# Moving the magnitude sums of ternary weights between engines and stages of a fused attention and gated feed-forward layer

## What was changed

The 88 blocks of down are summed on ScalarE during gate and up, one in each step, through two new buffers `wfx`. Of the 176 blocks of gate and up, 36 are summed in `P1`, 64 in `P1B` (both on ScalarE) and 76 on VectorE in the attention, 6 in a head. In stage one ScalarE's own queue now carries the loads for the sums, two ahead, and the stores of v. Down's threshold is made in the output projection, from a product of TensorE behind the second of its 32 tiles. The 8-bit tiles' places in `P1B` are spread over all of it.

```diff
-    DEV_AT = {c: s for s, c in enumerate((3, 9, 15, 21, 27, 33, 39, 47))}
-    XQ_AT = {c: s for s, c in enumerate((8, 14, 20, 26, 32, 38, 44, 52))}
+    DEV_AT = {c: s for s, c in enumerate(range(5, 56, 7))}
+    XQ_AT = {c: s for s, c in enumerate(range(9, 60, 7))}
...
-    ABS_1 = {t: (2 * (t - 4), 2 * (t - 4) + 1) for t in range(4, NT)}
-    N_1 = 2 * (NT - 4)
-    ABS_1B = {c: N_1 + c - c // 4 for c in range(64) if c % 4 < 3}
-    N_S = N_1 + 48
+    ABS_1, tile, vs = {}, 0, 0
+    for i, item in enumerate(P1):
+        if item[0] == "T":
+            tile = item[1]
+        else:
+            vs += 1
+            if tile >= 4 and (vs % 2 == 0 or tile == NT - 1):
+                ABS_1[i] = len(ABS_1)
+    N_1 = len(ABS_1)
+    ABS_1B = {c: N_1 + c for c in range(64)}
+    N_S = N_1 + 64
...
-        ABS_V[n] = list(range(a_next, min(a_next + (2 if n % NG >= 4 else 1), len(abs_src))))
+        ABS_V[n] = list(range(a_next, min(a_next + (0, 0, 0, 0, 1, 1, 2, 2)[n % NG], N_G)))
...
     # SyncE, stage one: no loads for sums, no stores of v any more
-            if item[0] == "T" and item[1] in ABS_1:
-                for a in ABS_1[item[1]]:
-                    load_abs(a)
-            if item[0] == "V":
-                if late is not None:
-                    store_v(late)
...
     # SyncE, gate and up
+        def load_abs_d(it):
+            if it >= 2:
+                sp.wait_ge(act.h, at["abs_d", it - 2])
+            at["abs_in_d", it] = s_absD[it % 2].did(sp.dma_start(
+                out=wfx[it % 2][:], in_=dwt_r[:, it * 1024:(it + 1) * 1024]), 16)
...
         for it in range(NCH):
             store_h(it)
+            if it + 2 < NCH:
+                load_abs_d(it + 2)
...
         sp.wait_ge(dve.h, at["hmax", NCH - 1])
+        sp.wait_ge(act.h, at["abs_d", NCH - 1])
         for c in range(6):
             load_h(c)
...
     # TensorE, output projection
+            if it == 1:
+                te.wait_ge(dve.h, at["th_part_d"])
+                at["wsum_d"] = pe.did(te.matmul(d_ps[0][:, 0:1], ones_f[:], wabs_s[:, 1:2], start=True, stop=True))
...
     # VectorE, after the last h
-        at["rsd2"] = scalar1(rsd2[:], rsd2[:], thp[:, 1:2], ALU.mult)
+        v.wait_ge(act.h, at["abs_d", NCH - 1])
+        own()
+        at["th_part_d"] = did(v.reduce_sum(wabs_s[:, 1:2], wabs_d[:], axis=AX.X))
...
         for it in range(4 * NOWN):
+            if it == 4:
+                v.wait_ge(act.h, at["wsum", 1])
+                threshold(1, N_DW)
+                at["rsd2"] = scalar1(rsd2[:], rsd2[:], thp[:, 1:2], ALU.mult)
...
     # ScalarE, stage one
             if i % 4 == 3:
-                at["vst", store] = act.n
+                j, b = V_STORES[store]
+                own()
+                at["vst_out", store] = s_vst[store % 2].did(sc.dma_start(
+                    out=vsc[4 * b:4 * b + 4, :, 4 * j:4 * j + 4, :].rearrange("h p t d -> p h (t d)"),
+                    in_=vst[store % 2].ap().rearrange("p (h e) -> p h e", h=4)), 16)
...
+        def load_abs(a):
+            at["abs_in", a] = s_absS[a % 2].did(sc.dma_start(
+                out=wfp[a % 2][:], in_=gwt_r[:, a * 1024:(a + 1) * 1024]), 16)
...
         def absolute(a):
-            _, col, tgt = abs_src[a]
-            sc.wait_ge(s_abs[a % 2].h, at["abs_in", a])
+            sc.wait_ge(s_absS[a % 2].h, at["abs_in", a])
             at["abs", a] = did(sc.activation(wfp[a % 2][:], wfp[a % 2][:], ACT.Abs,
-                                             accum_out=tgt[:, col:col + 1]))
+                                             accum_out=wabs_g[:, a:a + 1]))
+            if a + 2 < N_S:
+                own()
+                load_abs(a + 2)
...
     # ScalarE, gate and up, at the end of each step
+            sc.wait_ge(s_absD[it % 2].h, at["abs_in_d", it])
+            at["abs_d", it] = did(sc.activation(wfx[it % 2][:], wfx[it % 2][:], ACT.Abs, accum_out=wabs_d[:, it:it + 1]))
...
     # ScalarE, output projection
+            if it == 3:
+                sc.wait_ge(pe.h, at["wsum_d"])
+                at["wsum", 1] = did(sc.copy(wsum[:, 1:2], d_ps[0][:, 0:1]))
```

More of the change, by code:

```diff
@@ L108, in build_nc @@
     s_abs = [sem(f"s_abs{i}") for i in range(4)]
+    s_absS = [sem("s_absS0"), sem("s_absS1")]
+    s_absD = [sem("s_absD0"), sem("s_absD1")]
     s_vst = [sem("s_vst0"), sem("s_vst1")]
@@ L233, in build_nc @@
     hgb = [sb(f"hgb{i}", 512, F32, es_h, "right") for i in range(4)]
-    keep = [sb("keep0", 8 * 256 + 16 * 256, F32, es_h, "right")]
+    wfx = [sb(f"wfx{i}", 1024, F32, es_h, "right") for i in range(2)]
+    keep = [sb("keep0", 16 * 256, F32, es_h, "right")]
     es_pg = ExitStack()
@@ L339, in o_at @@
         return c // 3, (c % 3) * VD
-    abs_src = [(gwt_r, j, wabs_g) for j in range(176)] + [(dwt_r, j, wabs_d) for j in range(88)]
-    ABS_1 = {t: (2 * (t - 4), 2 * (t - 4) + 1) for t in range(4, NT)}
-    N_1 = 2 * (NT - 4)
-    ABS_1B = {c: N_1 + c - c // 4 for c in range(64) if c % 4 < 3}
-    N_S = N_1 + 48
+    N_G, N_D = 176, 88
+    ABS_1, tile, vs = {}, 0, 0
[9 more added lines that the diff above has]
+    N_S = N_1 + 64
     ABS_V = {}
@@ L351, in build_nc @@
     for n in range(14 * NG):
-        ABS_V[n] = list(range(a_next, min(a_next + (2 if n % NG >= 4 else 1), len(abs_src))))
+        ABS_V[n] = list(range(a_next, min(a_next + (0, 0, 0, 0, 1, 1, 2, 2)[n % NG], N_G)))
         a_next += len(ABS_V[n])
-    assert a_next == len(abs_src)
+    assert a_next == N_G and N_D == NPAIR * NOWN
     NPAIRS = 8 * NPAIR
@@ L386, in sync_program @@
         at["x", 1] = s_x[1].did(sp.dma_start(out=xf[1][:], in_=xfull[128:256, :]), 16)
[L388 to L394, removed]
         def load_abs(a):
-            src, col, _ = abs_src[a]
             if a >= N_S + 4:
                 sp.wait_ge(dve.h, at["abs", a - 4])
-            elif a >= N_S:
+            else:
                 sp.wait_ge(act.h, at["abs", N_S - 1])
-            elif a >= 2:
-                sp.wait_ge(act.h, at["abs", a - 2])
-            k = (a - N_S) % 4 if a >= N_S else a % 2
+            k = (a - N_S) % 4
             at["abs_in", a] = s_abs[k].did(sp.dma_start(
-                out=wfp[k][:], in_=src[:, col * 1024:(col + 1) * 1024]), 16)
-        late = None
-        order = {key: i for i, key in enumerate(V_STORES)}
+                out=wfp[k][:], in_=gwt_r[:, a * 1024:(a + 1) * 1024]), 16)
         for item in P1:
@@ L421, in sync_program @@
                     sp.dma_start(out=xf[t % 2][:], in_=xfull[(t + 2) * 128:(t + 3) * 128, :]), 16)
-            if item[0] == "T" and item[1] in ABS_1:
-                for a in ABS_1[item[1]]:
-                    load_abs(a)
-            if item[0] == "V":
-                if late is not None:
-                    store_v(late)
-                    late = None
-                if item[1] % 4 == 3:
-                    late = order[item[1] // 4, item[2]]
         sp.wait_ge(dve.h, at["ln", NT - 1])
@@ L433, in sync_program @@
         at["x", NT] = s_x[0].did(sp.dma_start(out=xf[0][:], in_=xown[0:128, :]), 16)
-        store_v(15)
         def load_w(q):
@@ L451, in sync_program @@
         for c, (t, b) in enumerate(P1B):
[L452 to L455, removed]
             if c - 2 in XQ_AT:
@@ L461, in sync_program @@
                 load_w(1)
-            if c in (50, 53):
-                load_w(2 if c == 50 else 3)
-        store_v(31)
+            if c in (52, 55):
+                load_w(2 if c == 52 else 3)
         for k in range(2):
-            sp.wait_ge(s_vst[k].h, s_vst[k].n)
+            sp.wait_ge(s_vst[k].h, at["vst_out", 30 + k])
             sp.wait_ge(s_xqw[k].h, s_xqw[k].n)
@@ L491, in sync_program @@
             for a in ABS_V.get(n - 1, ()):
-                if a + 4 < len(abs_src):
+                if a + 4 < N_G:
                     load_abs(a + 4)
@@ L522, in sync_program @@
             out=O_sb.ap().rearrange("p (h c) -> p h c", h=H), in_=osc.rearrange("h p c -> p h c")), 16)
+        def load_abs_d(it):
[3 more added lines that the diff above has]
+                out=wfx[it % 2][:], in_=dwt_r[:, it * 1024:(it + 1) * 1024]), 16)
+        load_abs_d(0)
+        load_abs_d(1)
         for it in range(NCH):
             store_h(it)
+            if it + 2 < NCH:
+                load_abs_d(it + 2)
         for k in range(4):
@@ L621, in pool_program @@
                 for k in range(2):
-                    po.wait_ge(dve.h, at["abs", len(abs_src) - 1])
+                    po.wait_ge(dve.h, at["abs", N_G - 1])
                     load_pair(k)
@@ L744, in score @@
                 te.wait_ge(dve.h, at["th_part"])
-                ins = te.matmul(bank[:, 0:2], ones_f[:], wabs_s[:], start=True, stop=True)
+                ins = te.matmul(bank[:, 0:1], ones_f[:], wabs_s[:, 0:1], start=True, stop=True)
             elif kind == "v":
@@ L1038, in absolute @@
         def absolute(a):
-            _, col, tgt = abs_src[a]
             v.wait_ge(s_abs[(a - N_S) % 4].h, at["abs_in", a])
             own()
```

(36 more changed lines are left out.)

## What the kernel has to compute

```python
xn  = layernorm(x)                                   # x: 2 x 4096 x 2048
# attention, 16 heads of 128, causal, no softmax
q, k, v = xn @ Wq.T, xn @ Wk.T, xn @ Wv.T            # q, k: feature map layernorm(. * gamma + beta)
attn = mask * (q @ k.T / sqrt(128)) ** 2
att  = (attn @ v / (sum(attn) + 1e-5)) @ Wo.T
# feed-forward with ternary weights and 8-bit activations
def bit_linear(x, w, g):
    s = 1 / max(mean(abs(w)), 1e-5)                  # one number for the whole of w
    wq = clip(round(w * s), -1, 1) / s
    return quant8(rms_norm(x, g)) @ wq.T
gate, up = split(bit_linear(xn, gate_w))             # gate_w: 11264 x 2048
y   = bit_linear(silu(gate) * up, down_w)            # down_w: 2048 x 5632
out = x + att + y
```

## The kernel as it stood

| what | value |
|---|---|
| median of 3 executions | 2610.64 us (2607.59 to 2715.9) |
| profiled execution | 2614.52 us; span of its slowest core 2613.0 us |
| spans of the 8 cores | 2579.8 to 2613.0 us, mean granted TensorE clock 0.970 to 0.985 |
| busy TensorE, VectorE, ScalarE, GpSimd | 94%, 63%, 46%, 16% of the span |
| chain of waits 60 to 320 us, by line | DMA xf<-xfull 30.2%, DMA wfp<-gwt_r 27.8%, PE v_ps 15.7% |
| a magnitude sum on ScalarE (L1312), mean of one | 1.053 us, 104 of them |
| attention, 900 to 1100 us | TensorE busy 190.91 us, VectorE 165.53 us |
| transfers | 498.82 MB, mean 191 GB/s |

### One profiled run, no edit

How to read it: one execution, slowest core, us unless ns; L and a number is a source line. 1 busy time by engine, 2 the same in 40 slices (tenths; PEclk the granted TensorE clock), 3 DMA queues, 4 the chain that set the end, 5 groups by cost and what they waited for, 6 DMA issues and landing times.

```text
span 2613.0 us, 50694 instructions; the slowest of 8 cores (2579.8 to 2613.0 us)
## 1 busy us (share of the span) xinstructions
PE 2445.8 (94%) x13900; PEld 1211.9 (46%) x14178; DVE 1651.6 (63%) x2278; ACT 1194.2 (46%) x2094; POOL 430.4 (16%) x807
## 2 busy tenths in 40 slices
PE   5889989989999999999999879999999998899999
PEld 2444434434555555555555434444444444444444
DVE  4656234444878888887886467667776635565554
ACT  1545323334555555555555555445444424443332
POOL 0000000001323332232323331111111100011110
PEclk8999988899999999999999989999999999999999
DMA  8999766565655555555552387555655468877664
GB/s 186 281 274 284 198 163 187 171 193 175 181 176 174 169 171 169 180 177 169 172 162 61 121 284 241 187 180 194 202 186 196 154 145 230 218 230 231 200 211 153
DMA packets 182085, 498.82 MB, mean 191 GB/s; under 512 B 18880, under 2 KB 60224, under 8 KB 175936
## 3 DMA queue, kind: packets, MB, share of 16 engines
q1 hardware_dynamic: 139920, 333.01, 41.7%
q0 software_dynamic: 41904, 162.55, 21.4%
HBM read 451.18 MB, written 61.08 MB: 196 GB/s over the span
## 4 chain that ended last, share of the span: by engine, by line
PE 65%; DVE 14%; DMA 13%; issue 4%; ACT 2%; SPq 1%; DVEq 0%; ACTq 0%; POOL 0%; POOLq 0%
PE j_ps L730 12%; PE d_ps L884 12%; PE ups L846 11%; PE gps L836 11%; DMA wfp<-gwt_r 7%; PE j_ps L733 4%; DMA xf<-xfull 4%; PE s_ps L755 4%; PE v_ps L700 4%; PE o_ps L777 3%; PE wops L862 3%; DVE wst L997 2%; DMA hgr<-hgscr 2%; DVE bst L941 1%; DVE wmean L999 1%
## 5 line engine op out<-in xcount | busy, mean ns | idle before, releaser
L1371 ACT ACTIVATE s<-s_ps,rk 128x512 bf16<-128x512 f32 (+3 forms) x768 | 445.3, 581 | 318.1 <-PE s_ps L755 287.9
L730 PE MATMUL j_ps<-xnT,wkf 128*128 128x512 bf16 x1953 | 542.6, 378 | 10.7 <-issue 3.0
L700 PE MATMUL v_ps<-wvb,xnT 128*128 128x512 bf16 x1997 | 488.5, 405 | 34.2 <-ACT vst L1303 16.0
L618 POOL TENSOR_TENSOR s<-s,maskb 128x128 bf16<-128x128 bf16 x512 | 275.6, 543 | 709.2 <-ACT s L1371 694.7
L700 PEld LDWEIGHTS v_ps<-wvb,xnT 128*128 128x128 bf16 x2048 | 209.1, 103 | 297.5 <-issue 143.8
L836 PE MATMUL gps<-terng,xqT 128*128 128x512 bf16 x1378 | 317.1, 380 | 2.3 <-DVE st L1054 0.8
L846 PE MATMUL ups<-ternu,xqT 128*128 128x512 bf16 x1381 | 316.3, 379 | 1.4
L884 PE MATMUL d_ps<-dtern,hqT 128*128 128x512 bf16 x1379 | 304.2, 380 | 3.5 <-DVE hqT L1245 2.0
L755 PE MATMUL s_ps<-qT,kT 128*128 128x512 bf16 (+3 forms) x737 | 237.8, 323 | 35.6 <-ACT rk L1365 12.9
L730 PEld LDWEIGHTS j_ps<-xnT,wkf 128*128 128x128 bf16 x2048 | 191.5, 97 | 140.5 <-issue 2.5
L777 PE MATMUL o_ps<-vt,s 128*128 128x129 bf16 x2304 | 250.4, 220 | 4.4 <-POOL s L618 2.0
(11 more groups left out here) (120 smaller groups left out, 2548.2 us busy)
## 6 DMA issues: line engine op xcount, KB each, us to landing
wfp<-gwt_r SPq DMA_DIRECT2D x176, 512.0 KB, 5.3
wfp<-gwt_r POOLq DMA_DIRECT2D x176, 512.0 KB, 4.7
wfp<-dwt_r SPq DMA_DIRECT2D x88, 512.0 KB, 4.6
wfp<-dwt_r POOLq DMA_DIRECT2D x88, 512.0 KB, 6.0
xf<-xfull SPq DMA_DIRECT2D x32, 1024.0 KB, 9.9
hgscr<-hgb SPq DMA_DIRECT2D x88, 256.0 KB, 2.4
hgr<-hgscr SPq DMA_DIRECT2D x88, 256.0 KB, 4.0
vsc<-vst SPq DMA_DIRECT2D x32, 520.0 KB, 7.4
```

The source lines that it names most:

```text
L618: at["mask", u] = pool.did(po.tensor_tensor(s2[u % NS2][:, 0:128], s2[u % NS2][:, 0:128], maskb[:, slot * 128:(slot + 1) * 128], ALU.mult))
L700: ins = te.matmul(v_ps[i % 4][:], xv[:, j, f, s * 128:(s + 1) * 128], wvb[m % 2][:, f * 512:(f + 1) * 512], start=(f == 0), stop=(f == 15))
L730: ins = te.matmul(j_ps[c % 2][:], wkf[h % 2][:, f * 128:(f + 1) * 128], xv[:, j, f, :], start=(f == 0), stop=(f == 15))
L1371: at["s_read", x] = did(sc.activation(s2[u % NS2][:, 0:w], s_ps[x % 2][:, 0:w], ACT.Square, scale=rk[:, c + slot:c + slot + 1]))
```

## On the chip

The kernel now needs 1.6% less time.

The kernel after takes 2565.75 us (median; lowest 2564.54), the kernel before 2609.11 us beside it: a ratio of 0.9835 with a 95% interval of [0.9813, 0.9857], about 43 us less. One execution of four of each kernel (2838.68 and 2715.9 us) fell into a slower state of the chip and is left out of the ratio. The slowest core's span in the profiled executions is 2562.6 us against 2613.0 us.

What follows compares the result with a forecast made beforehand. The prediction took SyncE's shared queue to hold up the first 300 us and TensorE to bound the second part and gate and up: 2610.6 - 18 - 1 + 1 + 1 = about 2594 us, range 2574 to 2613.

Steps and rivals of the forecast that it cites:

- TensorE is bound there: Second part of stage one: 64 sums instead of 48 change nothing, as TensorE is bound and ScalarE has room; no term given.
- The shared queue: First 300 us: SyncE's one queue holds loads of x and of weights for the sums, so x waits behind them.
- The size in the first part: From 60 to 300 us: 18 us off TensorE's 28 us of idle time; part of the last 11 us stays.
- The attention: 84 sums leaving VectorE are nearly worthless, as TensorE's busy share is 94.7% against 95.5%; 1 us off.
- Gate and up: 88 loads and sums come in; DMA about 0.82, ScalarE about 165 of 250 us, TensorE sets the pace; 1 us added.
- strongest way to the other side: Gate and up: slower weight loads make silu late, TensorE loses some 0.4 us in each of 88 steps, 35 us; 2628 us.
- The output projection: The new wait on down's total falls under the 5.00 us reload of h; no cost beyond 1 us.

## Looking back

### Why the prediction was wrong

The prediction had the direction and missed the size: it took about 17 us off, and about 43 us came off.

**The main cause.** The kernel became faster because stage one, before the attention, got 51 us shorter (598.8 to 547.6 us as the sum of its two parts' medians), by two causes that have little to do with each other. In its first part, where x is normalised and transposed, 20 blocks of weights fewer are loaded for the magnitude sums (the sums of the weights' absolute values): with the numbers and places of the sums of after and the old shared queue the part takes 255.0 us instead of 278.8, and with the old number but only the bytes cut it takes 261.4 us. In its second part, where the core's own 8 tiles are put into 8-bit form beside the products for v, the loads for the sums and the stores of v no longer stand in SyncE's program behind a store that waits for VectorE. Moving these loads and stores to ScalarE's queue alone, on the kernel before, takes the part from 320.0 to 289.1 us, and moving only the stores of the 8-bit tiles to GpSimd does the same (289.0 us). The part differs by some us between executions (314.4 us in another run that leaves it as it was), so this is worth 25 to 31 us. The 16 more sums that the second part then gets cost some of it again: 306.0 us with the 8-bit tiles at their old places, 298.2 us as the change has them.

**The step that failed: "TensorE is bound there".** The prediction gave nothing for the second part, about 280 to 600 us, where 21.8 us came off, and said that TensorE is bound there and ScalarE has room. The windows of the slowest core show TensorE busy nearly all of the time (length, then busy time and instructions of TensorE, its weight loads, VectorE, ScalarE and GpSimd, then the granted clock, DMA share, GB/s):

```profile
360.00:420.00 60.00, 59.47 (x260) 26.72 (x265) 28.93 (x39) 17.15 (x32) 1.59 (x3) 0.81 0.53 152
420.00:480.00 60.00, 59.64 (x250) 26.07 (x253) 25.32 (x32) 20.94 (x40) 1.06 (x2) 0.81 0.64 192
```

The same windows after, again on the slowest core:

```profile
360.00:420.00 60.00, 58.65 (x293) 27.52 (x297) 31.72 (x39) 30.33 (x54) 1.06 (x2) 1.00 0.79 231
420.00:480.00 60.00, 56.33 (x285) 26.88 (x290) 28.66 (x36) 28.18 (x51) 1.59 (x3) 0.97 0.78 239
```

A busy share of 99% went with fewer instructions of TensorE, 510 in 120 us against 578, and with a granted clock of 0.81. These two columns were the sign that the share says little here: the slow clock drew the products out until they filled time in which other cores waited. Core 0 of the same execution, with a clock of 1.00 and 0.94 in these windows, stood idle for 6.4 and 7.1 us, made about as many weight loads (533 against 518), and its second part took 320.1 us, where this core's took 322.7 us. So neither TensorE nor its clock set the pace of the part. The chain of waits of this part would have shown it too: only 21.0% of its length from 300 to 600 us are products for v, and most of the rest are loads (28.8% those for the sums), stores and VectorE's quantising. On busy shares the Trainium skill ("Perfetto Trace Analysis", section "Identifying the Most-Contended Engine") says that the matmul's busy share does not tell how near TensorE is to its limit, and names the achieved share of the peak operations (MFU) and the busy share of weight loads instead. The rows here agree on the busy share; the weight loads' share shows little in them, 26.72 of 60 us before and 27.52 after.

**The shared queue was named for the wrong part.** The prediction said that in the first 300 us the loads of x wait behind the loads for the sums in SyncE's one queue. The chain does alternate between the two, but there this order costs only 4 to 6 us, hardly more than the part differs between executions: with the queue split alone it took 274.7 us instead of 278.8. The part was bound by the transfers themselves, at a DMA share of 0.94 to 0.96 and 269 to 290 GB/s, and only fewer bytes gave them room. The second part moved less than that, 152 to 192 GB/s in these windows, and there the queue cost 25 to 31 us. Here the order in the queue cost most where the queue stood still, and little where it was full. The Trainium skill ("DMA: Bandwidth & Descriptors", section "Issuing engines are not separate DMA queues") says that transfers run on the same 16 DMA engines whichever engine started them, and that starting them on several engines at once saves only the time that issuing takes. The first part agrees (4 us from the second queue alone). The second part does not, for its 25 to 31 us are more than issuing time: they come from a wait in the issuing engine's program (78.8 us in 7 waits before), which held back the transfers behind it.

**The size in the first part.** The prediction took off 18 of TensorE's 28 us of idle time from 60 to 300 us and expected part of the last 11 us to stay. The first part lost 29.4 us, so this term was too small by 11 us. From 60 to 240 us the idle time fell from 17.2 to 2.1 us, the granted clock rose from 0.94 and 0.99 to 1.00, and TensorE was busy for 8.6 of the 10 us from 240 to 250 us, where the last transposes now are.

**The attention.** For the 84 sums taken off VectorE there one microsecond was given, 6.5 came. The prediction compared busy shares of two stretches (95.5% and 94.7%) that hold different work, and took them for a proof that VectorE's sums cost nothing. The difference is small and even: with 160 sums there the attention took 913 to 914 us in four kernels, with 76 it took 906 to 907 us in four others. Whether VectorE's time or the transfers make it was not tried.

**Gate and up.** The steady state came as forecast: TensorE busy for 248.79 of 250 us before and after, DMA at 0.82 and ScalarE at 159.53 us where 0.82 and about 165 were expected. The term was 1 us and measured 8.6. What the prediction had as its strongest way to the other side, ScalarE waiting in order on a sum's load so that silu is late, did happen, but not in each of 88 steps: on the slowest core ScalarE waited four times, 39.0 us in all and 20.0 us at the longest, at blocks whose load met large loads. The first of these events made TensorE wait 4.97 us for silu, and its next group of products took 1.6 us more. With the first two of down's loads issued ahead of the 4 MB load of the attention's result, gate and up took 610.1 instead of 615.0 us; the rest of the 8.6 us is not accounted for in full. A second event lies near the end, where a block took 30.32 us beside the two weight loads of the output projection; TensorE waited 0.7 us for silu there.

**The output projection.** As forecast, the wait for the new total of down's sums stayed under the reload of h: 154.2 us against 154.4 for the output projection.

### What to carry to other kernels

Read an engine's program as a queue of waits: one store that waited for another engine's late work held up the loads and stores behind it here, and it showed as a wait of the issuing engine (78.8 us), not as a busy queue. Before a stretch is called bound by TensorE, compare its count of products and its granted clock with a stretch that runs at full pace, and with another core of the same execution: here one core was busy 99% of the time at a clock of 0.81, while another at 1.00 stood idle for 6.4 of 60 us and got as much done. Where a new stream of loads is put in front of an in-order engine, look at where it meets the few large loads, not only at its mean rate.

### What the runs showed of the hardware

Adding 88 loads of 0.5 MB took the transfers of gate and up from 189 to 263 GB/s and the DMA share from 0.58 to 0.82 (1750 to 2000 us) while TensorE kept its 248.79 busy us of 250. A 0.5 MB load that was issued behind a 4 MB load on the same queue landed after 15.68 us, where the median of the 88 is 5.8 us. One wait of TensorE cost more than its length: after 4.97 us of waiting for silu, the next group of products took 5.20 us where its neighbours take 3.62 us (the timeline of after):

```profile
1507.92 3.62 PE L841 MATMUL ups<-ternu,xqT 128*128 128x512 bf16 x16
1516.50 5.20 PE L831 MATMUL gps<-terng,xqT 128*128 128x512 bf16 x15 [4.97 <-ACT silu L1405]
1521.53 3.62 PE L841 MATMUL ups<-ternu,xqT 128*128 128x512 bf16 x16
```

The windows around it show the granted clock, the number before the last two:

```profile
1510.00:1514.00 4.00, 1.53 (x8) 0.49 (x5) 0.00 (x0) 1.45 (x3) 0.00 (x0) 1.00 0.65 246
1514.00:1518.00 4.00, 1.50 (x4) 0.57 (x5) 1.84 (x3) 2.77 (x4) 1.05 (x2) 0.79 0.43 131
1518.00:1522.00 4.00, 3.95 (x15) 1.60 (x15) 3.42 (x5) 4.00 (x7) 0.01 (x1) 0.78 0.72 176
1522.00:1530.00 8.00, 8.00 (x39) 3.61 (x38) 6.90 (x10) 5.52 (x11) 2.09 (x4) 1.00 1.00 347
```

TensorE had stood still, the clock fell from its upper level of 2.4 GHz to a mean of 0.79 and 0.78 of it while the products began again, and it was full from 1522 us on. In the kernel before, cores 2 and 3 had a granted clock of 0.81 in every 10 us from 360 to 510 us with TensorE busy for 9.9 to 10 of them, after idle times of 6.5 and 5.1 us between 340 and 350 us; cores 0 and 1, on the same die, had no such stretch. Why is not known.
